# Grouped attention: ScalarE writes the mask into two of the four score fills, and the sine product of the late block moves behind the normalized output

**Profile.** How to read it: one execution, slowest core, us unless ns; L and a number is a source line. 1 busy time by engine, 2 the same in 40 slices (tenths; PEclk the granted TensorE clock), 3 DMA queues, 4 the chain that set the end, 5 groups by cost and what they waited for, 6 DMA issues and landing times. The chain is left out here.

```text
span 3213.2 us, 57423 instructions
## 1 busy us (share of the span) xinstructions
PE 2953.7 (92%) x21735; PEld 1736.4 (54%) x21736; DVE 2120.8 (66%) x2722; ACT 1565.0 (49%) x2659; POOL 925.7 (29%) x1387
## 2 busy tenths in 40 slices
PE   7999979999899899999999997899999987989997
PEld 4444323333466668888787774222222226767775
DVE  5666878998655654444553448999999954741177
ACT  3232337787445543333333332799999993221132
POOL 4454433333300011202112456133333320001164
PEclk9999979998999999999999998899999997989898
DMA  4223626555310234545541224233333333459886
GB/s 123 82 86 90 162 69 164 158 157 157 128 36 16 66 114 124 169 125 166 158 136 57 89 81 144 72 94 99 95 94 95 104 96 96 130 189 393 313 250 172
DMA packets 371013, 413.55 MB, mean 129 GB/s; under 512 B 62561, under 2 KB 247393, under 8 KB 369506
## 3 DMA queue, kind: packets, MB, share of 16 engines
q1 hardware_dynamic: 221872, 258.28, 26.4%
q10 hardware_dynamic: 126338, 94.40, 9.6%
q0 software_dynamic: 22528, 57.19, 5.9%
HBM read 299.82 MB, written 108.92 MB: 127 GB/s over the span
## 5 line engine op out<-in xcount | busy, mean ns | idle before, releaser
L557 ACT ACTIVATE c_probs<-c_st 128x512 f32<-128x512 f32 x1536 | 834.8, 597 | 171.5 <-PE c_st L473 159.8
L247 DVE TENSOR_REDUCE c_maxes<-c_s 128x2 f32<-128x1024 f32 x753 | 881.6, 1211 | 40.4 <-PE c_s L237 39.0
L490 PE MATMUL c_o<-c_probs,c_v_aug 128*32 128x256 f32 x6144 | 497.3, 396 | 46.7 <-ACT c_o_raw L567 28.8
L237 PE MATMUL c_s<-c_k_st,c_q_st 48*128 48x512 bf16 (+1 forms) x1506 | 331.0, 437 | 43.5 <-DVE c_maxes L247 25.3
L473 PE MATMUL c_st<-c_q_st,c_k_st 51*128 51x512 bf16 (+1 forms) x1536 | 321.2, 394 | 6.6 <-DVE c_y L604 5.1
L490 PEld LDWEIGHTS c_o<-c_probs,c_v_aug 128*32 128x32 f32 x6144 | 124.4, 108 | 318.2 <-issue 215.8
L237 PEld LDWEIGHTS c_s<-c_k_st,c_q_st 48*128 48x128 bf16 (+1 forms) x1506 | 96.4, 125 | 367.1 <-issue 248.5
L3256 DVE TENSOR_TENSOR f_w_lo<-f_w_raw,f_w_hi 128x1536 fp32r<-128x1536 f32 x64 | 117.9, 1842 | 97.1 <-ACT f_w_hi L3232 96.9
L473 PEld LDWEIGHTS c_st<-c_q_st,c_k_st 51*128 51x128 bf16 (+1 forms) x1536 | 143.4, 128 | 57.3 <-issue 23.9
L3232 ACT ACTIVATE f_w_hi<-f_w_raw 128x1536 fp32r<-128x1536 f32 x64 | 95.2, 1488 | 87.6 <-PE f_out_ps L3222 41.0
L3581 POOL CAST f_parts<-f_ctx 128x512 bf16<-128x512 f32 x16 | 13.2, 828 | 413.9 <-DMA f_ctx<-in_ctx 413.9
(11 more groups left out here) (481 smaller groups left out, 5931.3 us busy)
## 6 DMA issues: line engine op xcount, KB each, us to landing
f_w_raw<-in_f_win ACTq DMA_DIRECT2D x88, 256.0 KB, 3.1
f_w_raw<-in_f_wup ACTq DMA_DIRECT2D x88, 256.0 KB, 3.5
f_w_raw<-in_f_wdown ACTq DMA_DIRECT2D x88, 256.0 KB, 3.7
c_o_dram<-c_o_raw SPq DMA_DIRECT2D x64, 256.0 KB, 2.6
f_x<-x_dram SPq DMA_DIRECT2D x48, 256.0 KB, 4.1
c_k_dram<-f_parts ACTq DMA_DIRECT2D x96, 128.0 KB, 2.8
c_q_dram<-a_parts SPq DMA_DIRECT2D x96, 128.0 KB, 2.5
c_q_st<-c_q_dram SPq DMA_DIRECT2D x128, 96.0 KB, 2.2
```

The lines of the kernel that those rows point to most:

```text
L237: mm = nc.tensor.matmul(out[:, half, :], q_st[r:r + ROWS, s, i, tt * P:(tt + 1) * P], k_st[r:r + ROWS, s, i, :], start=True, stop=True)
L247: nc.vector.tensor_reduce(maxes[:, j % 2, :].rearrange("p (h r) -> p h r", h=2)[:, :, i * KT + tt], s1_ps[:, i, :, :] if pair is None else ...
L490: mm = nc.tensor.matmul(o_ps[32 * h:32 * h + 32, queries], v_aug[:, (j // NG) % NBS, st, head_of(j, h), :], probs[:, (st * 4 + i * 2 + hal ...
L557: nc.scalar.activation(probs[:, e % 8, :], st_ps[:, st_bank(j, e), :], ACT.Exp).then_inc(exp_done, 1)
```

**Timings so far.**

| | before |
|---|---|
| time, median of 3 | 3214.45 us (3209.01 to 3221.3) |
| profiled execution, its own time | 3214.94 us |
| its span | 3213.2 us |
| TensorE busy | 2953.7 us (92%) |
| VectorE busy | 2120.8 us (66%) |
| ScalarE busy | 1565.0 us (49%) |
| GpSimd busy | 925.7 us (29%) |

**Task.**

```python
def _L0_attn_ref(x, Wq, Wk, Wv, Wo, b_out):          # 32 heads of 16, 8 key heads
    q = (x @ Wq).reshape(b, T, N_HEADS, hd).transpose(0, 2, 1, 3)
    k = (x @ Wk).reshape(b, T, N_KV_HEADS, hd).transpose(0, 2, 1, 3)
    v = (x @ Wv).reshape(b, T, N_KV_HEADS, hd).transpose(0, 2, 1, 3)
    q = _apply_rope(q, cos, sin)
    k = _apply_rope(k, cos, sin)
    qg = q.reshape(b, N_KV_HEADS, N_GROUPS, T, hd)
    scores = jnp.einsum('bkgtd,bksd->bkgts', qg, k) / jnp.sqrt(jnp.asarray(hd, x.dtype))
    scores = jnp.where(causal[None, None, None, :, :], scores, jnp.asarray(-jnp.inf, x.dtype))
    attn = jax.nn.softmax(scores, axis=-1)
    ctx = jnp.einsum('bkgts,bksd->bkgtd', attn, v)
    ...
    return ctx @ Wo + b_out

x = _layernorm(x + _L0_attn_ref(x, ...), axis=-1)
...
```

**Change tried.** ScalarE copies the mask into the four banks, behind the row maxima that free them, for the second half of the scores (from the second batch on) and for the first half of the transposed scores; TensorE no longer multiplies the mask into these and begins at once with the products that accumulate on it. The transposed maxima go to a bank of `a_proj` instead of the first bank of `a_sc`, so the transposed scores no longer wait for `split_max`. VectorE's `times_sin` of the last block of each step, which stood before `split_max`, stands behind `normalize` and `add_v_bias` of the next iteration.

```diff
-        NEXT_V, VALUES = 3, 4
-        filled = [(0, 3), (VALUES, 0)] + [(0, k) for k in blocks_of(0)]
+        NEXT_V, VALUES, MAXES = 3, 4, 5
+        filled = [(0, 3), (VALUES, 0)] + [(0, k) for k in blocks_of(0)] + [(MAXES, 0)]
...
-            filled += [(1, b - 2)] * (b >= 2)
+            filled += [(1, b - 2)] * (b >= 2) + [(MAXES, b + 1)] * (b + 1 < B)
...
+            elif kind == MAXES:
+                pe.wait_ge(m_step, 2 * (n + 1))
...
                     for j in range(4):
+                        if half == 1 and b > 0:
+                            pe.wait_ge(mask_seeded, 4 * (b - 1) + j + 1)
+                            continue
                         if half == 1:
                             pe.wait_ge(max_done, 8 * b + j + 1)
...
                 def transpose_max(b):
+                    wait_bank_free(pe, MAXES, b)
                     pe.wait_ge(max_done, 8 * (b + 1))
-                    nc.tensor.transpose(sc_ps[0:KV * I, 0, 0:P], maxes[:, b % 2, :], ident[:, :]).then_inc(mT_full, 1)
+                    nc.tensor.transpose(bank_of(MAXES, b)[0:KV * I, 0:P], maxes[:, b % 2, :], ident[:, :]).then_inc(mT_full, 1)
 
                 def scores_t(b, half):
 
                     for j in range(4):
-                        if half == 1:
-                            pe.wait_ge(exp_done, 8 * b + j + 1)
-                        elif j == 0:
-                            pe.wait_ge(m_step, 2 * (b + 1))
+                        if half == 0:
+                            pe.wait_ge(mask_t_seeded, 4 * b + j + 1)
+                            continue
+                        pe.wait_ge(exp_done, 8 * b + j + 1)
...
+                def four(m):
+                    return m[:, :].rearrange("p (o s) -> p o s", o=1).to_broadcast([P, 4, P])
+
+                def seed_mask(b):
+
+                    for j in range(4):
+                        act.wait_ge(max_done, 8 * b + j + 1)
+                        nc.scalar.activation(sc_ps[:, j, :].rearrange("p (i s) -> p i s", i=4), four(mask), ACT.Copy
+                                             ).then_inc(mask_seeded, 1)
+
+                def seed_mask_t(b):
+
+                    for j in range(4):
+                        act.wait_ge(max_done, 8 * b + 4 + j + 1)
+                        nc.scalar.activation(sc_ps[:, j, :].rearrange("p (i s) -> p i s", i=4), four(mask_t), ACT.Copy
+                                             ).then_inc(mask_t_seeded, 1)
...
                 for k in blocks_of(0):
                     take(act, 0, k)
+                seed_mask_t(0)
...
                     for k in blocks[:-1]:
                         take(act, 0, k)
+                    if b + 1 < B:
+                        seed_mask(b + 1)
                     if b + 9 < B:
                         x_high(b + 9)
                     for k in blocks[-1:]:
                         take(act, 0, k)
                     if b % 4 == 0 and b < 12:
                         pad_k(b // 4 + 1)
+                    if b + 1 < B:
+                        seed_mask_t(b + 1)
                     if b >= 2:
                         take(act, 1, b - 2)
...
                 split_max(0)
-                times_sin(dve, 0, second)
+                late = [second]
 
                 for b in range(B):
                     blocks = blocks_of(b + 1)
                     if b > 0:
                         normalize(b - 1)
                     add_v_bias(b)
+                    for k in late:
+                        times_sin(dve, 0, k)
+                    late = blocks[-1:]
...
                     if b + 1 < B:
                         row_max(b + 1, 1)
-                    for k in blocks[-1:]:
-                        times_sin(dve, 0, k)
-                    if b + 1 < B:
                         split_max(b + 1)
```

More of the change, by code:

```diff
@@ L1566, in grouped_attention @@
                  "sums_full recip_done o_normed proj_full x_biased y_done ln_step rstd_done x_done "
-                 "q_bias_done next_v_full next_v_done").split()
+                 "q_bias_done next_v_full next_v_done mask_seeded mask_t_seeded").split()
         (zeroed, set_done, w_hi_done, w_lo_done, x_hi_done, x_lo_first, x_lo_done, qk_full, raw_done, swapped, cos_done,
@@ L1570, in grouped_attention @@
          sums_full, recip_done, o_normed, proj_full, x_biased, y_done, ln_step, rstd_done, x_done,
-         q_bias_done, next_v_full, next_v_done) = [
+         q_bias_done, next_v_full, next_v_done, mask_seeded, mask_t_seeded) = [
              sem(f"{tag}_{n}") for n in names]
@@ L2258, in split_max @@
                         dve.wait_ge(m_ld, 32 * b)
-                    turned = sc_ps[0:KV * I, 0, 0:P]
+                    turned = bank_of(MAXES, b)[0:KV * I, 0:P]
                     nc.vector.tensor_scalar(m_parts[:, 0, :], turned, -1.0, None, ALU.mult).then_inc(m_step, 1)
```

**Effect.** New time over old: 0.9949, so faster.

| | before | after |
|---|---|---|
| time, median of 12 | 3208.48 us | 3189.69 us (3182.89 to 3200.64) |
| ratio to before | | 0.9949, 95% interval 0.9934 to 0.9963 |
| span of the profiled execution | 3213.2 us | 3188.4 us |
| start of the last normalized output of the changed stage | 433.78 us | 421.02 us |

The change made the kernel faster by 18.8 us, by the interval 12 to 21 us (0.37% to 0.66% of 3208.48). The stage that it touches ended 12.8 us sooner in the profiled executions.

The account below looks back on a forecast made before the run. TensorE was taken to bound the first stage; 2.1 us in each of twelve batches (25.7 us) plus 0.3 us in each of the last four gave 27 us, less 3. Likeliest 3190.5 us, 8 in 10 between 3182 and 3206.

Parts of the forecast that it names:

- TensorE bounds the stage: First stage, 230 to 320 us: TensorE busy 85.55 of 90 us at full clock, ScalarE only 27.01 us.
- four mask matmuls ahead of the second score half are worth 1.04 us: Second score half: four mask matmuls leave TensorE, and the whole 1.04 us they take in a row is won.
- ScalarE's copies are ready in time: Second score half: copies done near 264.2 us, before the projection lets the scores begin at 265.65 us.
- the transposed half is worth 1.1 us: Transposed scores: split 0.8 us earlier without the sine product before it, output projection 1.1 us earlier, at best 1.2.
- every one of twelve batches with a late block gains 2.1 us: Twelve batches with a late block: 1.04 + 1.1 = 2.1 us each, 25.7 us together.
- the delayed rotation on GpSimd holds ScalarE's copies back: Batches where the later GpSimd rotation holds ScalarE back: 3 us taken off the sum of 27 us.
- the last four batches give 0.3 us each: Last four batches, where no sine product stood before the split: little gain, an estimated 0.3 us each.

**Why the time was forecast rightly, and where its sum was off.**

**The main cause.** The kernel is faster because ten steady batches of the first attention take 235.1 instead of 253.1 us, 18.0 us less, at full granted clock. In most of them 0.9 us comes from the mask matmuls gone from the second score half and 1.2 us from the transposed scores and the output projection behind them, which start earlier. 5.7 us of the 18.0 go back in the one batch with the first score of the following stage, so that the stage ends 12.8 us sooner in the profiled pair. The median over twelve executions fell from 3208.5 to 3189.7 us, 18.8 us, with an interval of 12 to 21 us. 3190.5 us had been forecast, a gain of 24 us from the 3214.45 us then known.

**That TensorE bounds the stage** was right: it is busy 220.3 of 235 us in the steady part after the change and 237.4 of 253 us before. Its work became 17 us lighter and the ten batches 18.0 us shorter.

**That four mask matmuls ahead of the second score half are worth 1.04 us** and that ScalarE's copies are ready in time was right but for the size: 0.89 us. The copies end at 252.29 us, the products behind them start at 253.82 us, when the projection lets TensorE go; but matmuls in a row overlap by some 0.1 us, so that removing four that span 1.04 us brings less.

**That the transposed half is worth 1.1 us, bounded by VectorE's chain to the normalized output,** was right too, and brought 1.2 us, its best case: from the transpose to the output projection it was 6.17 us and is 4.95 us. The transpose is now followed by the split after 0.31 instead of 1.11 us, and TensorE waits 0.8 us per batch for the normalized output. Six of ten steady batches gained 2.1 us; the two small errors of the terms cancel. The runs of each part alone size them: with only the sine product moved a batch takes 22.9 instead of 23.69 us (0.8 won); with only the mask copies 22.36 us where the clock held (1.3 won). Together they make 2.1.

**The parts don't add up over the stage, though, and this was not forecast.** Over the ten batches the sine product alone won 7.3 us, the mask copies alone 0.8 us, both together 18.0 us. With the copies alone TensorE waited 0.58 us for the rows of the maxima and right behind it 0.96 us for the normalized output, after which an output projection took 3.01 instead of 1.98 us; the granted clock over the ten batches was 0.95 instead of 1.00, so part of their work ran at 1.2 instead of 2.4 GHz. It did so in seven of the ten; in three the same two waits left it at 1.00, and what decides that is open. The earlier split removes the first wait and shortens the second to 0.8 us, and the clock holds in all ten. That is why the two belong together: the reordering on VectorE pays for the saving on TensorE.

**That every one of twelve batches with a late block gains 2.1 us** is the step that failed, by three things.

First, four of the ten steady batches gained less. The forecast took off 3 us for batches in which the delayed rotation on GpSimd holds ScalarE's copies back, and 3.1 us were missing (ten times 2.11 less 18.0). The agreement is luck: they were lost not at the copies but at two other waits. Timelines of the changed kernel, one batch with two blocks and one with one:

```profile
123.02 1.30 POOL L1781 TENSOR_TENSOR a_q_t<-a_turned_c,a_turned_s 128x512 f32<-128x512 f32 x1 [8.54 <-DVE a_turned_s L1720]
...
125.96 1.26 POOL L2369 TENSOR_TENSOR a_x_lo<-a_x_t,a_x_hi 128x512 fp32r<-128x512 f32 x1
...
127.32 1.16 PE L1981 MATMUL a_proj<-a_x_hi,a_w_hi 128*128 128x512 f32 x4 [0.29 <-issue]
```

```profile
158.09 1.50 DVE L1747 TENSOR_SCALAR a_x_new<-a_y,a_mv,a_rstd 128x512 f32<-128x512 f32 x1 [1.17 <-POOL a_rstd L1792]
...
163.52 0.27 PE L2043 MATMUL a_proj<-a_ident,a_maxes 128*32 128x128 f32 x1 [0.39 <-DVE a_maxes L2279]
```

GpSimd's rotation waits for the sine product until 123.02 us, and the low part of the inputs behind it is done at 127.2 us; by the code the first projection of a new group waits for it, and it starts at 127.32 us. That costs two batches some 0.5 us each. In the other, VectorE waits 1.17 us for GpSimd's reciprocal root before the normalization, comes late to the row maxima, and TensorE waits 0.39 us before the transpose; such batches gain 1.6 us. A wait for the row maxima before the transpose (0.33 and 0.31 us) also stands in the two batches of the first kind, which therefore gain only 1.1 us. That the rotation is behind the first loss is borne out by the kernel with the sine product moved alone, where the same two batches gained 0.4 instead of 0.8 us. For the row maxima it is read from the order on the engines only, and in the batches of the first kind not all of it is the rotation's: with the mask copies alone and the product in its old place, one such batch at full clock gained 1.0 instead of 1.3 us.

Second, the first batch gained nothing (25.58 against 25.26 us). By the code it could gain least: its second score half keeps its mask matmuls, and its late sine product stood behind the split already. Beyond that, ScalarE takes the second projection before it copies the transposed mask. TensorE waits 2.71 us for the copy, and the key projection behind it takes 2.04 instead of 1.13 us, as this timeline of the changed kernel shows:

```profile
46.02 1.14 PE L2057 MATMUL a_sc<-a_q_t,a_k_pad 32*128 32x512 f32 x8 [2.71 <-ACT a_sc L2200]
...
47.09 2.04 PE L1989 MATMUL a_proj<-a_ctx,a_next_wk 128*128 128x512 f32 x2
```

As that step varies by 2.1 us with equal code, how much of it the copy costs stays open.

Third, and largest: the batch with the first score of the following cross attention lost 5.7 us instead of gaining 2.1. Its loads are queued behind the send of the split maxima. TensorE arrives 0.42 us sooner after the split, and the last load lands 0.75 us later, for a reason that no trace here shows. It had waited 1.12 us there before, at full clock, and now waits 2.29 us, and then works at granted clock 0.62 and 0.53 over 12 us. This was tested. With four of the eight loads moved ahead of the send, the step took 23.02 instead of 28.88 us; with the loads where they were and ten extra matmuls filling the wait, 24.21 us at clock 1.00, although TensorE had more to do. A first attempt, all eight loads ahead, moved the wait to the maxima's rows (3.27 us) and the step stayed at 27.60 us, which is the same cause by another transfer. In the kernel before, the eight loads ahead brought only the 1.1 us of the wait. The Trainium skill, "TensorE: Matmul & The Clock Gate", section "HAM oscillation — how this bites in real kernels", describes waits for transfers, of some 3 to 5 us in its example, after which the matmuls start at the low clock. The trace agrees, and here a shorter wait was enough (2.29 us, with one of 0.82 us 2 us ahead of it; then 0.62). Its section "Why this matters for your kernels" advises against idle gaps of TensorE between matmuls, and the kernel with the wait filled agrees (1.00).

**That the last four batches give 0.3 us each** was too much: 0.6 us in all. No sine product stood before their split, and TensorE waits 1.50 us for the mask copy there, where the matmuls of the mask had taken 1.23 us (340.40 us in the kernel before). No projection stands between the two score halves in these batches that could cover the copy. The changed kernel:

```profile
329.42 1.15 PE L2033 MATMUL a_sc<-a_k_pad,a_q_t 32*128 32x256 f32 x16 [1.50 <-ACT a_sc L2193]
```

**What the whole time hides.** By the steps, 27 us less 3 was forecast for the stage and 12.8 us came; the forecast time was nevertheless met, and its 24 us stand against 18.8. That 3190.5 us lies within 1 us of the measured 3189.7 us is in part luck: the gain was forecast 5 us too large, from a time before that was 6 us too high. The profiled pair differs by 24.8 us, of which 12 lie behind the stage, in code that is the same: the body of the first cross attention, from its first to its last residual sum, took 340.3 us before and 331.7 after, one part of the mixture 175.0 and 165.9 us. In the six other profiles the first took 331.7 (the kernel before with early loads) to 339.1 us, the second 165.4 to 167.6 us. So this part isn't the change's. Whether the median's surplus of 6 us over the 12.8 us of the stage is more than this scatter is not settled: it lies within the interval.

**What to carry to other kernels.**

Where one engine bounds a stage, take a chain's releasing operation forward in the same change that lightens the engine; otherwise the lighter engine only arrives sooner at its waits, and on TensorE a wait can cost more than it lasts, by the clock behind it (2.3 us of waiting and 4.7 us of slow clock in the dear batch here). When TensorE gets faster, look for the one-off places where a transfer is queued behind something of fixed timing, here the loads for the next stage, and check what your earlier issue pushes back in the same queue. Judge a gain of a few microseconds by steps in the trace, not by the whole time, whose scatter was larger here.

**What the runs showed of the hardware.**

- A wait of 2.29 us on TensorE, with one of 0.82 us 2 us ahead of it, was followed by granted clock 0.62 and 0.53 over 12 us. Two short waits 0.5 us of work apart, of 0.58 and 0.96 us, were followed by 0.64 over 4 us; but of ten such pairs in one kernel (0.51 to 0.61 and 0.93 to 1.03 us) three left the clock at 1.00. So did a wait of 0.8 us in each batch, one of 1.12 us and those of 1.50 us in the last batches.
- Ten matmuls of no use in the wait of 2.29 us made the batch 4.67 us shorter.
- ScalarE's copy of a 128x128 bf16 mask, repeated four times, into a PSUM bank took 601 ns, as long as an exponential of 128x512 f32 (601 ns).
- Four loads of query or key rows took SyncE's queue 1.7 to 2.3 us to issue in most places, but 2.4 to 3.9 us in some. The first attempt at earlier loads met such a place (3.94 and 1.93 us for its eight loads), so that the send behind them came late.
